# One GNN layer on one core: the rows of x are dealt to tiles in fours, the first eight chunks end in another order, and output and residual DMAs are split by partition

## What was changed

Within a quadrant, partition c of a tile held row t x 32 + c of x; now four consecutive rows of x lie on one partition, in four neighbouring tiles (`T = 4`), so that a partition's piece of x is one run of 2 KB instead of runs of 512 B. To match, a transpose reads every fourth column of the window of adj. The list of loads is written anew for the first eight chunks, whose last windows now come three loads apart. The first load comes in three pieces instead of two. Stores and residual loads are issued as two halves by partition, one on each queue, the store one place earlier. A throwaway square root is taken ahead of the first real one, some of ScalarE's DMA issues come a few places later, and the moments are signalled pair by pair.

```diff
@@ -24,6 +24,8 @@
     CHUNK = 512
     CHUNKS = N // CHUNK
     BLOCKS = CHUNK // QUAD
+
+    T = 4
     W = 512
     WINDOWS = N // NQ // W
     PAIRS = W // QUAD // 2
@@ -38,8 +40,8 @@
     ACC_RING = 4
     LOW_LAG = 3
     VECTOR_LAG = 2
-    PIECES = 2
-    PW = W // PIECES
+
+    PIECE = [range(0, 2), range(2, 4), range(4, 8)]
 
 
     KINDS = ("PGGDGPGG" "PGGDGPGG" "PGGDGPPG" "PGGDGPGG")
@@ -50,8 +52,10 @@
 
 
     WINDOW = [(0, 0), (1, 0), (2, 0), (3, 0), (0, 1), (1, 1), (2, 1), (0, 2),
-              (1, 2), (2, 2), (0, 3), (3, 1), (1, 3), (3, 2), (2, 3), (3, 3)]
-    WINDOW += [(u, w) for u in range(4, CHUNKS) for w in range(WINDOWS)]
+              (1, 2), (2, 2), (0, 3), (3, 1), (3, 2), (1, 3), (4, 0), (4, 1),
+              (2, 3), (4, 2), (5, 0), (3, 3), (5, 1), (5, 2), (4, 3), (6, 0),
+              (6, 1), (5, 3), (6, 2), (7, 0), (6, 3), (7, 1), (7, 2), (7, 3)]
+    WINDOW += [(u, w) for u in range(8, CHUNKS) for w in range(WINDOWS)]
 
     ORDER = [(v, g) for v in range(len(WINDOW)) for g in range(PAIRS)]
     CHUNK_OF = [WINDOW[v][0] for v, _ in ORDER]
@@ -84,10 +88,12 @@
     X_AFTER_WINDOW = {1: 3, 3: 4, 5: 5}
 
 
-    COPY_AFTER, BACK_AFTER, SUM_AFTER, WRITE_AFTER, STORE_AFTER = 5, 7, 11, 13, 15
+    COPY_AFTER, BACK_AFTER, SUM_AFTER, WRITE_AFTER, STORE_AFTER = 5, 7, 11, 13, 14
+
+    RESIDUAL_PLACE = [END[0] - WINDOWS * PAIRS] + [END[u] + STORE_AFTER for u in range(CHUNKS - 1)]
 
     adj_v = adj.rearrange("(u j r) (q w c) -> u q w r j c", j=BLOCKS, r=QUAD, q=NQ, w=WINDOWS)
-    x_k = x.rearrange("(q t c) f -> q c t f", q=NQ, c=QUAD)
+    x_k = x.rearrange("(q g c t) f -> q c g t f", q=NQ, c=QUAD, t=T)
     x_m = x.rearrange("(u p s) f -> u p s f", p=P, s=S)
     h_m = L0_gnn_h.rearrange("(u p s) f -> u p s f", p=P, s=S)
     out_m = out.rearrange("(u p s) f -> u p s f", p=P, s=S)
...
         eps = sb("eps", [P, 1])
-        stats = sb("stats", [P, MOST, 6])
+        first_root = sb("first_root", [P, 1])
+        stats = sb("stats", [P, 2, 2, 6])
         moments = sb("moments", [P, 2, MOST, 2])
         root = sb("root", [P, 2, MOST])
         recip = sb("recip", [P, 2, MOST])
...
@@ -174,15 +181,16 @@
                               adj_v[u, q, w]).then_inc(window_loaded[v % ADJ_RING], 16)
 
         def load_first_piece(eng, quadrants, b):
+            a, e = 2 * QUAD * PIECE[b][0], 2 * QUAD * (PIECE[b][-1] + 1)
             for q in quadrants:
-                eng.dma_start(adj_sb[q * QUAD:(q + 1) * QUAD, 0, :, b * PW:(b + 1) * PW],
-                              adj_v[0, q, 0, :, :, b * PW:(b + 1) * PW]).then_inc(first_piece_loaded[b], 16)
+                eng.dma_start(adj_sb[q * QUAD:(q + 1) * QUAD, 0, :, a:e],
+                              adj_v[0, q, 0, :, :, a:e]).then_inc(first_piece_loaded[b], 16)
 
         def load_x(eng, quadrants, lg):
             a, b = GROUP[lg][0], GROUP[lg][-1] + 1
             for q in quadrants:
-                eng.dma_start(h_plain[q * QUAD:(q + 1) * QUAD, a:b, :, :].rearrange("p k t f -> p (k t) f"),
-                              x_k[q, :, 2 * a:2 * b, :]).then_inc(x_loaded[lg], 16)
+                eng.dma_start(h_plain[q * QUAD:(q + 1) * QUAD, a:b, :, :].rearrange("p (g k) t f -> p g (k t f)", k=T // 2),
+                              x_k[q, :, 2 * a // T:2 * b // T].rearrange("c g t f -> c g (t f)")).then_inc(x_loaded[lg], 16)
 
         def wait_window_free(eng, v):
             eng.wait_ge(pair_turned, (v - ADJ_RING + 1) * PAIRS)
@@ -196,23 +204,28 @@
         def tiles_of(lg):
             return 2 * len(GROUP[lg])
 
+
+
+        def store(eng, quadrants, u):
+            rows = slice(quadrants[0] * QUAD, (quadrants[-1] + 1) * QUAD)
+            eng.wait_ge(out_ready, u + 1)
+            eng.dma_start(out_m[u, rows], out_sb[rows, :].rearrange("p (s f) -> p s f", f=F)).then_inc(out_stored, 16)
+
+        def load_residual(eng, quadrants, u, to, of):
+            rows = slice(quadrants[0] * QUAD, (quadrants[-1] + 1) * QUAD)
+            if u > 0:
+                eng.wait_ge(out_ready, u)
+            eng.dma_start(to[rows, :].rearrange("p (s f) -> p s f", f=F), of[u, rows]).then_inc(res_loaded, 16)
+
         @block.sync
         def _(sp):
-            def load_residual(u):
-                if u > 0:
-                    sp.wait_ge(out_ready, u)
-                sp.dma_start(h_res.rearrange("p (s f) -> p s f", f=F), h_m[u]).then_inc(res_loaded, 16)
-
-            def store(u):
-                sp.wait_ge(out_ready, u + 1)
-                sp.dma_start(out_m[u], out_sb.rearrange("p (s f) -> p s f", f=F)).then_inc(out_stored, 16)
-
             half = (0, 1)
             load_x(sp, half, 0)
             load_first_piece(sp, half, 0)
             load_x(sp, half, 1)
+            load_first_piece(sp, half, 1)
             load_x(sp, half, 2)
-            load_first_piece(sp, half, 1)
+            load_first_piece(sp, half, 2)
             load_window(sp, half, 1)
             load_x(sp, half, X_AFTER_WINDOW[1])
             load_window(sp, half, 2)
@@ -223,14 +236,13 @@
                         load_window(sp, half, v)
                         if v in X_AFTER_WINDOW:
                             load_x(sp, half, X_AFTER_WINDOW[v])
-                if s == END[0] - WINDOWS * PAIRS:
-                    load_residual(0)
                 for u in range(CHUNKS):
                     if s == END[u] + STORE_AFTER:
-                        store(u)
-                        if u + 1 < CHUNKS:
-                            load_residual(u + 1)
-            sp.wait_ge(out_stored, 16 * CHUNKS)
+                        store(sp, half, u)
+                    if s == RESIDUAL_PLACE[u]:
+                        load_residual(sp, half, u, x_res, x_m)
+                        load_residual(sp, half, u, h_res, h_m)
+            sp.wait_ge(out_stored, 32 * CHUNKS)
 
         @block.gpsimd
         def _(pool):
...
@@ -320,33 +332,33 @@
                 act.wait_ge(low_used, NTH_SPLIT[END[u]] + 1)
                 if u > 0:
 
-                    act.wait_ge(out_stored, 16 * u)
+                    act.wait_ge(out_stored, 32 * u)
                 nc.scalar.copy(acc_sb[:, :], acc[:, u % ACC_RING, :]).then_inc(acc_copied, 1)
-
-            def load_residual(u):
-                if u > 0:
-                    act.wait_ge(out_ready, u)
-                act.dma_start(x_res.rearrange("p (s f) -> p s f", f=F), x_m[u]).then_inc(res_loaded, 16)
 
             half = (2, 3)
             load_x(act, half, 0)
             load_first_piece(act, half, 0)
             load_x(act, half, 1)
+            load_first_piece(act, half, 1)
+
+            act.wait_ge(const_ready, 1)
+            nc.scalar.activation(first_root[:, :], eps[:, :], ACT.Sqrt)
+            take_root(0)
             load_x(act, half, 2)
-            load_first_piece(act, half, 1)
-            take_root(0)
-            for s in range(PLACES + COPY_AFTER + 1):
+            load_first_piece(act, half, 2)
+            for s in range(PLACES + STORE_AFTER + 1):
                 if s == 2:
                     load_window(act, half, 1)
+                if s == 4:
                     load_x(act, half, X_AFTER_WINDOW[1])
-                if s == 6:
+                if s == 7:
                     load_window(act, half, 2)
                 for v in range(ADJ_RING, len(WINDOW)):
                     if s == (v - ADJ_RING + 1) * PAIRS:
                         wait_window_free(act, v)
                         load_window(act, half, v)
-                        if v in X_AFTER_WINDOW:
-                            load_x(act, half, X_AFTER_WINDOW[v])
+                    if v in X_AFTER_WINDOW and s == (v - ADJ_RING + 1) * PAIRS + 4:
+                        load_x(act, half, X_AFTER_WINDOW[v])
                 for lg in range(1, GROUPS):
                     if s == ROOT_PLACE[lg]:
                         take_root(lg)
@@ -358,20 +370,26 @@
                 for u in range(CHUNKS):
                     if s == END[u] + COPY_AFTER:
                         copy_acc(u)
-                    if s == (END[u - 1] + STORE_AFTER if u else END[0] - WINDOWS * PAIRS):
-                        load_residual(u)
+                    if s == END[u] + STORE_AFTER:
+                        store(act, half, u)
+                    if s == RESIDUAL_PLACE[u] + 1:
+                        load_residual(act, half, u, x_res, x_m)
+                    if s == RESIDUAL_PLACE[u] + 2:
+                        load_residual(act, half, u, h_res, h_m)
 
         @block.vector
         def _(dve):
             def moments_of_pair(k):
                 lg = GROUP_OF[k]
-                t = 2 * (k - GROUP[lg][0])
                 dve.wait_ge(x_loaded[lg], LOADED)
+                if k >= 2:
+
+                    dve.wait_ge(moments_ready, k - 1)
                 if k == GROUP[lg][0] and lg >= 2:
 
                     dve.wait_ge(scales_ready, lg - 1)
                 for i in range(2):
```

(26 more changed lines are left out.)

## The program it belongs to

```python
# x, h: (8192, 128) f32; adj: (8192, 8192) f32
y = maximum((x - mean(x, -1)) / sqrt(var(x, -1) + 1e-5), 0)
out = x + 0.9 * (adj @ y) + 0.1 * h
```

## Where the time went without the edit

| | us |
|---|---|
| median of 3 runs | 861.04 (856.73 to 863.55) |
| the profiled execution | 864.22, span 862.4 |
| TensorE busy | 787.8 (91% of the span) |
| VectorE busy | 702.8 (81%) |
| GpSimd busy | 727.5 (84%) |
| ScalarE busy | 424.5 (49%) |
| DMA | 285.75 MB, mean 331 GB/s |

### Profiler output for the unedited kernel

How to read it: one execution, slowest core, us unless ns; L and a number is a source line. 1 busy time by engine, 2 the same in 40 slices (tenths; PEclk the granted TensorE clock), 3 DMA queues, 4 the chain that set the end, 5 groups by cost and what they waited for, 6 DMA issues and landing times.

```text
span 862.4 us, 8272 instructions
## 1 busy us (share of the span) xinstructions
PE 787.8 (91%) x2848; PEld 535.7 (62%) x2848; DVE 702.8 (81%) x765; ACT 424.5 (49%) x478; POOL 727.5 (84%) x353
## 2 busy tenths in 40 slices
PE   2757999999975999999999999899998999999997
PEld 0434665676743676676767666566665767666665
DVE  4657999998972898998989878886987979788795
ACT  2535777554422454545545454553544545454453
POOL 2557999799864899898989889798888979888896
PEclk9678999999997999999999999999999999999999
DMA  9999999999999999999999999999999999999970
GB/s 274 333 334 320 279 317 331 363 369 338 358 359 225 313 353 357 376 364 371 366 348 373 327 353 333 374 336 342 349 339 366 320 364 359 344 358 352 369 236 12
DMA packets 152810, 285.75 MB, mean 331 GB/s; under 512 B 5313, under 2 KB 17601, under 8 KB 152769
## 3 DMA queue, kind: packets, MB, share of 16 engines
q1 hardware_dynamic: 77536, 144.71, 52.2%
q10 hardware_dynamic: 75232, 140.52, 49.8%
HBM read 281.02 MB, written 4.19 MB: 331 GB/s over the span
## 4 chain that ended last, share of the span: by engine, by line
PE 37%; DMA 34%; DVE 16%; issue 4%; ACT 3%; ACTq 3%; POOL 1%; SPq 0%; DVEq 0%; POOLq 0%
DMA adj_sb<-in_adj_dram 28%; PE acc L488 12%; PE acc L497 8%; PE acc L502 8%; PE acc L511 8%; DVE raw_t L422 8%; DMA out_dram<-acc_sb 4%; DVE plain_t L422 3%; ACTq L184 2%; ACT a_hi L317 2%; DVE a_lo L430 2%; DVE turned L422 1%; DMA x_res<-in_x_dram 1%; DMA h_plain<-in_x_dram 1%; POOL a_lo L265 1%
## 5 line engine op out<-in xcount | busy, mean ns | idle before, releaser
L265 POOL TENSOR_TENSOR a_lo<-raw_t,a_hi 128x1024 fp32r<-128x1024 f32 x304 | 718.1, 2400 | 113.7 <-ACT a_hi L317 113.5
L317 ACT CAST a_hi<-raw_t 128x1024 fp32r<-128x1024 f32 x304 | 317.8, 1050 | 330.2 <-DVE raw_t L422 298.1
L422 DVE STREAM_TRANSPOSE raw_t<-adj_sb 128x1024 f32<-128x1024 f32 x304 | 361.2, 1211 | 8.3 <-PE acc L511 7.5
L488 PE MATMUL acc<-plain_t,h_plain 128*128 128x512 f32 x576 | 275.1, 600 | 26.4 <-DVE plain_t L422 26.4
L497 PE MATMUL acc<-a_hi,h_hi 128*128 128x512 f32 x736 | 258.8, 433 | 40.5 <-ACT a_hi L317 40.1
L511 PE MATMUL acc<-a_lo,h_hi 128*128 128x512 f32 x736 | 262.8, 439 | 0.0
L422 DVE STREAM_TRANSPOSE plain_t<-adj_sb 128x1024 f32<-128x1024 f32 x144 | 175.9, 1221 | 80.4 <-DMA adj_sb<-in_adj_dram 59.5
L502 PE MATMUL acc<-a_hi,h_lo 128*128 128x512 f32 x736 | 232.5, 398 | 3.1 <-DVE h_lo L395 3.1
L497 PEld LDWEIGHTS acc<-a_hi,h_hi 128*128 128x128 f32 x736 | 136.9, 192 | 108.1 <-ACT a_hi L317 63.8
L511 PEld LDWEIGHTS acc<-a_lo,h_hi 128*128 128x128 f32 x736 | 140.3, 191 | 63.3 <-issue 38.1
L488 PEld LDWEIGHTS acc<-plain_t,h_plain 128*128 128x128 f32 x576 | 109.2, 191 | 111.3 <-issue 84.7
(11 more groups left out here) (21 smaller groups left out, 47.6 us busy)
## 6 DMA issues: line engine op xcount, KB each, us to landing
adj_sb<-in_adj_dram SPq DMA_DIRECT2D x126, 1024.0 KB, 16.0
adj_sb<-in_adj_dram ACTq DMA_DIRECT2D x126, 1024.0 KB, 18.9
h_res<-in_L_gnn_h_dram SPq DMA_DIRECT2D x16, 256.0 KB, 10.7
x_res<-in_x_dram ACTq DMA_DIRECT2D x16, 256.0 KB, 14.3
out_dram<-acc_sb SPq DMA_DIRECT2D x16, 256.0 KB, 17.1
adj_sb<-in_adj_dram SPq DMA_DIRECT2D x4, 512.0 KB, 10.3
adj_sb<-in_adj_dram ACTq DMA_DIRECT2D x4, 512.0 KB, 10.9
h_plain<-in_x_dram SPq DMA_DIRECT2D x6, 256.0 KB, 19.6
```

The source lines that it names most:

```text
L265: nc.gpsimd.tensor_tensor(a_lo[:, i % RAW_RING, :, :], raw_t[:, i % RAW_RING, :, :], a_hi[:, i % HIGH_RING, :, :].bitcast(fp32), ALU.subtr ...
L317: nc.scalar.copy(a_hi[:, i % HIGH_RING, :, :], raw).then_inc(a_hi_ready, 1)
L422: nc.vector.transpose(to.rearrange("p t (j r) -> p t j r", r=QUAD), blocks.rearrange("p j (t c) -> p t j c", c=QUAD)).then_inc(pair_turned, 1)
L488: last = nc.tensor.matmul(acc[:, u % ACC_RING, :], h_plain[:, k, i, :], plain_t[:, slot, i, :], start=(k == 0 and i == 0), stop=False)
```

## Forecast, written ahead of the run

The prediction took DMA traffic as the bound, with TensorE close behind, and summed 861 - 12 (chunk ends) - 8 (x in longer runs) - 3 (halved DMAs) = 838 us, range 820 to 858 in 8 cases of 10.

## On the chip

New time over old: 1.308, so slower.

The changed kernel takes 1123.72 us (median of 4 runs, 1122.97 to 1125.03); the kernel before, on the same chip, 858.88 us. The ratio is 1.308 (95% interval 1.301 to 1.316): slower by 265 us.

A forecast was written before the change was run, and what follows sets the result against it.

The forecast's parts named there:

- chunk ends: Where chunks 2 and 3 end in neighbouring loads: ends three loads apart remove the waits and slow DMA slices, 12 us.
- x in longer runs: Loads of x from 40 to 160 us: 2 KB runs instead of 512 B recover most of the rate shortfall, 8 us.
- halved DMAs: Stores and residual loads: halves by partition give both queues the same bytes, counted as 3 us.
- side risk: Transposes on VectorE reading elements 16 bytes apart: 30% more on each makes VectorE the limit, 890 us or above; slower: 0.14.

## Looking back

### Why the prediction was wrong

**The main cause: a read stride of 16 bytes.** The changed kernel took 1123.7 us against 858.9 us because each of the 512 transposes on VectorE reads every fourth fp32 column, and such a transpose takes 2.02 us instead of 1.21 us. The busy time of the transposes rose by 412 us, on an engine that had been busy for 703 us of 862; it swallowed VectorE's idle time, and VectorE became the limit at 1099 us busy of 1123. Shown from both sides: with contiguous reads put back and all else left changed, the kernel took 812.8 us; with the strided read alone put into the kernel before, it took 1133.8 us. Busy and idle add up: from contiguous to strided, VectorE has 1099.4 - 703.9 = 395.5 us more work and (811.2 - 703.9) - (1123.2 - 1099.4) = 83.5 us less idle time, which is the 312 us between the two spans. (These 395.5 us are less than the 412: neighbouring records overlap by about 0.1 us, the engine's busy time counts an overlap once, and with the stride the transposes stand closer together.)

**The step that failed.** The prediction summed the DMA side alone, 861 - 12 (chunk ends) - 8 (x in longer runs) - 3 (halved DMAs) = 838 us, and put the stride into the sum at nothing. It held it for a side risk: "no row shows VectorE doing this", 30% more on each transpose as its example, 890 us, at a chance of 0.14. That example was reckoned right: with every third column (12 bytes) a transpose took 30 to 34% more, VectorE was the limit, and the kernel took 901.2 us. The size at 16 bytes was not: the stride costs 67% more. The sum left out the term that was largest, and so the forecast pointed the wrong way. Not having a row for an instruction's new form is a reason for a wide range, and 820 to 858 us was too narrow for it: at 1.3 times a transpose's time the range already fails, and once VectorE is the limit, 512 of them make any misjudged 0.1 us into 51 us.

**How the stride costs.** Records of transposes overlap, so the cost is read from the distance between starts. The distance between the starts of two transposes of 1024 elements is 1.12 us for contiguous reads, 1.13 us at 8 bytes, 1.46 to 1.50 us at 12 bytes, 1.93 us at 16 bytes and 1.98 to 2.10 us at 32 bytes. The row of elements touches one piece of 16 bytes for every 4, 2, 1.33, 1 and 1 elements. A simple account fits the first four: 1.93 us for 1024 pieces, in proportion to the pieces, and never under the 1.12 us for the elements. It gives 0.97 us at 8 bytes (so the 1.12 us hold), 1.45 us at 12 and 1.93 us at 16; the 12 bytes were forecast by it before they were run. The small rise at 32 bytes it doesn't explain, and no run here does. The Trainium skill (SBUF — State Buffer, Specifications (TRN2)) says that SBUF is read in lines of 16 bytes, and that full bandwidth needs two or more accesses to each. By that rule 8 bytes are free and 16 bytes are not, and both runs agree. Another sentence of the same page of the Trainium skill (in the section Door 1: The DMA port swizzle) gives 4 fp32 elements as how far one can stride for free. Read as a stride of 4 elements, 16 bytes, this differs from the 1.93 us here, and the measurement decides.

Transfers into SBUF aren't the reason: the last eight transposes, with no transfer under way, took 1.96 to 2.01 us each.

**The mechanisms on the DMA side were there, but the kernel couldn't use them.** With contiguous reads the rest of the change made the kernel 50 us faster, where the prediction had 23 us: 10 us from 40 to 160 us, 20 us from 240 to 320 us and 20 us from 480 to 800 us.
- Chunk ends three loads apart, held for 12 us. (The prediction counted eleven slices at 205 GB/s and three behind them; there are ten, and four behind them, with the same sum.) The waits of 17.6 us for a store and 19.4 us for x_res were gone, and from 240 to 320 us TensorE did 302 matmuls instead of 228, at 0.266 us each 20 us. The rate alone undersized it, as the stall had also thrown TensorE back, whose granted clock was 0.89 in that stretch. The order of the loads and the store's earlier place weren't tried apart. With this and the x runs but without the halves the kernel was only 16 us faster than before (849.9 against 865.8 us), since part of what is won here is given back later: from 320 to 480 us that kernel did 553 matmuls at 350 GB/s, where the kernel before had done 601 at 363 GB/s.
- x in longer runs, held for 8 us. From 40 to 160 us 397 matmuls were done instead of 359, 10 us; with runs of 1 KB and without the halves it was 382, 6 us. The order of the loads and the moved issues act there as well, so neither is the price of the runs alone, but the term was of the right size. Runs of 1 KB with every second column brought nearly the same for the whole kernel: 814.2 against 812.8 us.
- Stores and residuals in halves, held for 3 us. With whole DMAs put back into the kernel that reads every second column, its time rose from 814.2 to 849.9 us, 33 us by the ratios to the kernel before. This term was undersized by a factor of ten. From 480 to 800 us, where the kernel before ran at 345 to 352 GB/s, the halves account for the last 20 us of the 50: without them 566 and 560 matmuls in each 160 us, as before (564 and 562), with them 601 and 597. The prediction took the DMA traffic for the bound because the DMA engines are busy in every slice; but their busy share was the same within 0.01 (1.06 and 1.05) at 350 and at 370 GB/s. How the 33 us divide between unequal bytes on the queues (144.7 and 140.5 MB) and the DMAs over all partitions that stand in the queue among the adj loads was not tried, and stays open; so does why the kernel before held 363 GB/s from 320 to 480 us with whole DMAs.

### What to carry to other kernels

Before a layout is changed to give a DMA longer runs, price the engine that must then read it: one instruction with the new access pattern, timed by the distance between starts, times its count. For fp32 on VectorE here, two elements in 16 bytes were free and one was not, and rows of x dealt in twos (every second column) took nearly all that the longer runs gave (814 us, 5.5% faster than before) where rows dealt in fours lost 31%. A small term is worth a run of its own too: halving stores and residual loads, held for 3 us, was worth 33. A busy share of one doesn't say that DMA is at its best rate: compare the rate with the highest that the slices show, here about 380 GB/s.

### What was not expected of the hardware

- A stream transpose of 128x1024 fp32 costs 1.12 us at strides of 4 and 8 bytes, 1.46 to 1.50 us at 12, 1.93 us at 16 and 1.98 to 2.10 us at 32: up to 16 bytes it goes by the 16-byte pieces touched, not by distance.
- In the slower forms the recorded duration outgrows the cost: 2.8 us against about 2.0 us between starts at 32 bytes. Even the VectorE subtraction that follows is then recorded with 1.72 us instead of 1.19 us.
- Three 256 KB transfers a chunk over all 128 partitions (two on one queue, one on the other) went with 350 GB/s in the steady stretches from 320 us on; the same bytes in halves, one on each queue, went with 367 to 370 GB/s. The busy share of the DMA engines hardly differed (1.06 and 1.05).
